# Values ahead of the attention's steps, projection and second norm eight steps in: a block of attention and slot experts on eight cores

### What is the reference?

```python
mod = (_silu(L0_c) @ L0_wmod).reshape(L0_c.shape[0], 6, 1, -1)
sa, ca, ga, sb, cb, gb = (mod[:, 0], mod[:, 1], mod[:, 2], mod[:, 3], mod[:, 4], mod[:, 5])
ga = (2 * (ga >= 0) - 1) * jnp.maximum(jnp.abs(ga), 0.25)
...
h = _layernorm(x, axis=-1) * (1 + ca) + sa
x = x + ga * _L0_attn_ref(h, w_qkv, proj, w_out, b_out)   # 7 wide windows, 8 heads of 128, 64 features
h = _layernorm(x, axis=-1) * (1 + cb) + sb
x = x + gb * _L0_ffn_ref(h, ...)                          # 8 experts of 512 slots, hidden 4096
```

### What does the change do?

All 17 value tiles are made in the loop ahead of the steps, and the value weight is no longer stored and read back. The value weight is loaded right behind `ca`'s weights into a raw copy and scaled from there, piece by piece, into the weight that the products read; tile 0 starts piece by piece too. `sa` and the shift row come in the middle of the loop, so the first nine value tiles are evicted without the row, and GpSimd adds it to them. The loads of the later weights wait for tiles of x, and the folds start at tile 11. In the steps, the projections are placed by the list `PS`: tile 0 in step 8, one tile a step to step 11, two a step from 12 to 16, one in 17 and 18; norm and turn follow one and two steps behind. The modulation rows of the second norm move to steps 0, 3, 5 and 7, `w_out` is scaled in steps 3 to 6, and the squares of the first eight slot tiles move from steps 1 to 8 to steps 6 to 13.

```diff
@@ -25,8 +25,12 @@
...
 NA = 17
-NV = 13
+NV = 17
 NS = 21
+DB = 9
+F0 = 11
+PS = (8, 9, 10, 11, 12, 12, 13, 13, 14, 14, 15, 15, 16, 16, 17, 18)
+CS_AT = {0: 0, 3: 1, 5: 2, 7: 3}
...
+def tiles(s, after):
+    return [t for t in range(NT) if PS[t] + after == s]
...
-                for n in range(4):
-                    e.dma_start(xr[n][:], dr["x"][n * 128:(n + 1) * 128, :]
-                                ).then_inc(xr_in[n], 16)
                 e.dma_start(ident_bf[:], dr["ident_bf"][:]).then_inc(id_in, 16)
+                for n in range(2):
+                    e.dma_start(xr[n], dr["x"][n * 128:(n + 1) * 128, :]).then_inc(xr_in[n], 16)
+                e.wait_ge(ca_in[1], 16)
...
                 e.wait_ge(wv_in[2], 16)
-                for n in range(4, NT + 4):
+                for n in range(4, NT):
...
                 for t in range(NT):
-                    if t == 8 and NV < NA:
-                        e.wait_ge(g_mm, G_NO[("qk", 3, 7)] + 1)
-                        e.wait_ge(wv_st, 16)
-                        e.dma_start(wqk, dr["wv_sp"][:]).then_inc(wv2_in, 16)
                     e.wait_ge(g_ev, G_NO[("p", t, 1)] + 1)
...
-                    if t < 5:
-                        load_slots(t + 3)
+                    if t < 6:
+                        load_slots(t + 2)
...
+                for p in range(4):
+                    e.dma_start(wv_raw[:, p * 2048:(p + 1) * 2048],
+                                dr["wv"][:, p * 2048:(p + 1) * 2048]).then_inc(wv_in[p], 16)
+                e.wait_ge(xr_in[1], 32)
                 for h in range(2):
-                    e.dma_start(sa_w[h][:, 0:4096], dr["wmod"][0, h]).then_inc(sa_in[h], 16)
-                for p in range(4):
-                    e.dma_start(wvo[:, p * 2048:(p + 1) * 2048],
-                                dr["wv"][:, p * 2048:(p + 1) * 2048]).then_inc(wv_in[p], 16)
+                    e.dma_start(sa_w[h], dr["wmod"][0, h]).then_inc(sa_in[h], 16)
+                e.wait_ge(xr_in[3], 32)
                 for p in range(4):
                     e.dma_start(wkT[:, p * 2048:(p + 1) * 2048],
                                 dr["wkT"][:, p * 2048:(p + 1) * 2048]).then_inc(wk_in, 16)
+                e.wait_ge(xr_in[3], 48)
...
+                def add_bv(i):
+                    e.wait_ge(v_ev, 2 * i + 2)
+                    e.tensor_tensor(v_at(i, 0, D), v_at(i, 0, D), bv_rep[:], ALU.add
+                                    ).then_inc(va_ok, 1)
+
+                e.wait_ge(bv_ok, 2)
+                e.wait_ge(n_ok, NT)
+                for i in range(5):
+                    add_bv(i)
                 e.wait_ge(v_mm, 2 * NV)
                 for p in range(4):
                     e.dma_start(wvo[:, p * 2048:(p + 1) * 2048],
                                 dr["w_out"][:, p * 2048:(p + 1) * 2048]).then_inc(wo_in, 16)
+                e.wait_ge(f_mm, 16)
+                e.dma_start(cs_kp, dr["wmod"][4, 1].rearrange("p (f n) -> p f n", n=1024)
+                            ).then_inc(cs_in[1], 16)
+                for h in range(2):
+                    e.dma_start(cs_xr[h], dr["wmod"][3, h]).then_inc(cs_in[2 + h], 16)
+                for i in range(5, DB):
+                    add_bv(i)
...
+                    for t in tiles(s, 0):
+                        add_gab(t)
...
+                    bk = [fb[2 * (i % 2) + half][:, 0:512] for half in range(2)]
+                    if i == 0:
+                        for j in range(DJ):
+                            e.wait_ge(wv_ok, j + 1)
+                            for half in range(2):
+                                c = j * D + half * 512
+                                mm = e.matmul(bk[half], xn_fm[:, j * N:j * N + 128],
+                                              wvo[:, c:c + 512], start=(j == 0),
+                                              stop=(j == DJ - 1))
+                                if j == DJ - 1:
+                                    mm.then_inc(v_mm, 1)
+                        return
                     for half in range(2):
...
+                def shift_values():
+                    e.wait_ge(sa_ok, 1)
+                    for j in range(DJ):
+                        for half in range(2):
+                            mm = e.matmul(fb[6 + half][:, 0:512],
+                                          sa_rep[:, j * 128:(j + 1) * 128],
+                                          wv_raw[:, j * D + half * 512:j * D + half * 512 + 512],
+                                          start=(j == 0), stop=(j == DJ - 1))
+                    mm.then_inc(bv_mm, 1)
...
-                e.wait_ge(sa_in[0], 16)
-                col_mod(sa_w, sa_in[1], fb[0])
-                e.wait_ge(sa_ok, 1)
...
-                e.wait_ge(wv_ok, DJ)
-                for i in range(max(NV, NT - 1)):
+                for i in range(F0 + 9):
...
+                    if i == 7:
+                        e.wait_ge(sa_in[0], 16)
+                        col_mod(sa_w, sa_in[1], fb[5][:, 8:16])
+                    if i == 8:
+                        shift_values()
+                    if i == F0:
                         e.wait_ge(bv_ok, 2)
-                    if 7 <= i < 15:
-                        bias(2 * (i - 7))
-                        bias(2 * (i - 7) + 1)
-                    if 6 <= i < 14:
-                        fold(2 * (i - 6))
-                        fold(2 * (i - 6) + 1)
+                    if F0 + 1 <= i:
...
+                    if s in CS_AT:
+                        k = CS_AT[s]
+                        row_mod(("cs", k), (flat(cs_ah), in_kphi, flat(cs_xr[0]),
+                                            flat(cs_xr[1]))[k], cs_in[k], 16)
...
-                    if 3 <= s < 3 + NT:
-                        project(s - 3, 0)
+                    for t in tiles(s, 0)[0:1]:
+                        project(t, 0)
                     if 1 <= s <= NA:
                         denom(s - 1, 1)
-                    if 3 <= s < 3 + NT:
-                        project(s - 3, 1)
-                    if s >= 5:
-                        turn_xn(s - 5)
+                    for t in tiles(s, 0)[0:1]:
+                        project(t, 1)
+                    for t in tiles(s, 0)[1:2]:
+                        project(t, 0)
+                        project(t, 1)
+                    for t in tiles(s, 2):
+                        turn_xn(t)
...
+                def scale_wv(j):
+                    e.wait_ge(wv_in[j // 2], 16)
+                    e.tensor_scalar(wvo[:, j * D:(j + 1) * D], wv_raw[:, j * D:(j + 1) * D],
+                                    oneca[:, j:j + 1], None, ALU.mult).then_inc(wv_ok, 1)
+
+                e.wait_ge(ca_ok, 1)
+                scale_wv(0)
+                scale_wv(1)
                 stats(2)
                 aggr(2)
+                scale_wv(2)
+                scale_wv(3)
                 stats(3)
...
+                for i in range(F0 + 9):
                     for half in range(2 if i < NV else 0):
                         e.wait_ge(v_mm, 2 * i + half + 1)
-                        e.tensor_tensor(v_at(i, half * 512, (half + 1) * 512),
-                                        fb[2 * (i % 2) + half][:, 0:512],
-                                        bv_rep[:, half * 512:(half + 1) * 512], ALU.add
-                                        ).then_inc(v_ev, 1)
+                        vh = v_at(i, half * 512, (half + 1) * 512)
+                        if i < DB:
+                            e.tensor_copy(vh, fb[2 * (i % 2) + half][:, 0:512]).then_inc(v_ev, 1)
+                        else:
+                            if i == DB and half == 0:
+                                e.wait_ge(bv_ok, 2)
+                            e.tensor_tensor(vh, fb[2 * (i % 2) + half][:, 0:512],
+                                            bv_rep[:, half * 512:(half + 1) * 512], ALU.add
+                                            ).then_inc(v_ev, 1)
                     if i + 3 < NT:
                         norm1(i + 3)
...
+                    for t in tiles(s, 2):
+                        floor2(t)
+                    for t in tiles(s, 1):
+                        mean2(t)
+                    for t in tiles(s, 1):
+                        center2(t)
...
+                    for t in tiles(s, 1):
+                        scale2(t)
...
+                    for t in tiles(s, 0):
+                        project_evict(t, 0)
+                        project_evict(t, 1)
...
-                    if 1 <= s < 9:
-                        e.wait_ge(sx_in, 16 * s)
+                    if 6 <= s < 14:
+                        e.wait_ge(sx_in, 16 * (s - 5))
                         e.activation(se_x, se_x, AF.Square, scale=1.0 / 32,
-                                     accum_out=ssq_se[:, s - 1:s]).then_inc(se_sq, 1)
```

(127 more changed lines are left out.)

210 lines of the change are left out of this document (84 added, 126 removed).

### Where does the old version spend its time?

The page is one execution under the profiler, slowest core; times in us unless marked ns, Lnnn a source line. Parts: engine busy times, 40 slices in busy tenths (PEclk is TensorE's granted clock), DMA queues, the critical chain, the costliest instruction groups (busy, mean ns, idle before and its releaser), DMA issues.

```text
span 1949.7 us, 24760 instructions; the slowest of 8 cores (1936.7 to 1949.7 us)
## 1 busy us (share of the span) xinstructions
PE 1845.6 (95%) x9490; PEld 864.1 (44%) x9490; DVE 757.3 (39%) x897; ACT 565.0 (29%) x873; POOL 154.0 (8%) x177
## 2 busy tenths in 40 slices
PE   2788996999999999999999999999999999999999
PEld 1343443444444444444444444444444444444444
DVE  2466898575565565200100010000000001169994
ACT  1143876544433343120211203021120303213221
POOL 2015543000000000000000000000000000000000
PEclk9889999899999999999999999999999999999999
DMA  9976444766899952430001000000001003367752
GB/s 172 216 190 123 163 162 108 201 182 180 191 185 194 206 146 105 151 130 12 33 6 38 1 26 18 17 27 12 33 6 38 1 16 135 108 208 246 234 189 74
DMA packets 71058, 218.54 MB, mean 112 GB/s; under 512 B 5664, under 2 KB 35744, under 8 KB 61600
## 3 DMA queue, kind: packets, MB, share of 16 engines
q1 hardware_dynamic: 54176, 150.36, 22.7%
q0 software_dynamic: 16768, 66.61, 18.9%
HBM read 197.04 MB, written 78.64 MB: 141 GB/s over the span
## 4 chain that ended last, share of the span: by engine, by line
PE 73%; DMA 5%; DVE 2%; ACT 1%; issue 1%; DVEq 0%; SPq 0%; ACTq 0%
PE bank L1307 23%; PE bank L1328 23%; PE bank L1374 9%; PE bank L1288 9%; PE bank L1263 8%; DMA rm_rep<-slot_embeds 4%; DMA xn_tm<-L_sp 1%; PE bank L1275 1%; DVE z_sl L1503 1%; PE bank L1361 1%; ACT reg_h L1619 0%; DVE reg_a L1467 0%; DVEq L1457 0%; DVE m_run L1452 0%; ACT rm_rep L1631 0%
## 5 line engine op out<-in xcount | busy, mean ns | idle before, releaser
L1660 ACT ACTIVATE reg_h<-bank 128x512 bf16<-128x512 f32 x256 | 152.8, 597 | 719.4 <-PE bank L1307 719.4
L1488 DVE TENSOR_TENSOR reg_e<-bank,gb_rep 128x512 bf16<-128x512 f32 x56 | 36.1, 686 | 690.3 <-PE bank L1328 690.3
L1263 PE MATMUL bank<-xn_fm,reg_h 128*128 128x512 bf16 x1024 | 228.6, 382 | 2.4 <-PEq L303 1.6
L1288 PE MATMUL bank<-reg_a,xn_tm 128*128 128x512 bf16 x1024 | 225.7, 379 | 1.6 <-DVE gb_rep L1537 1.1
L1328 PE MATMUL bank<-reg_a,reg_h 128*128 128x512 bf16 x1024 | 226.2, 379 | 0.0
L1328 PE MATMUL bank<-xn_tm,reg_h 128*128 128x512 bf16 x1024 | 226.2, 379 | 0.0
L1307 PE MATMUL bank<-reg_s,reg_f 128*128 128x512 bf16 x1024 | 222.6, 379 | 0.2 <-DVE reg_s L1477 0.2
L1307 PE MATMUL bank<-reg_s,xn_fm 128*128 128x512 bf16 x1024 | 222.5, 379 | 0.0
L1263 PEld LDWEIGHTS bank<-xn_fm,reg_h 128*128 128x128 bf16 x1024 | 100.5, 98 | 124.4 <-issue 6.5
L1307 PEld LDWEIGHTS bank<-reg_s,xn_fm 128*128 128x128 bf16 x1024 | 100.1, 98 | 121.2 <-issue 0.6
L1328 PEld LDWEIGHTS bank<-reg_a,reg_h 128*128 128x128 bf16 x1024 | 100.3, 98 | 120.8
(11 more groups left out here) (191 smaller groups left out, 1663.9 us busy)
## 6 DMA issues: line engine op xcount, KB each, us to landing
L_sp<-reg_h SPq DMA_DIRECT2D x32, 1024.0 KB, 9.9
xn_tm<-L_sp SPq DMA_DIRECT2D x20, 1024.0 KB, 12.6
xr<-x SPq DMA_DIRECT2D x28, 512.0 KB, 5.0
rm_rep<-slot_embeds SPq DMA_DIRECT2D x24, 512.0 KB, 15.4
w_bf<-w POOLq DMA_DIRECT2D x24, 512.0 KB, 22.2
x_sp<-xr SPq DMA_DIRECT2D x16, 512.0 KB, 3.1
reg_h<-se_t POOLq DMA_DIRECT2D x8, 1024.0 KB, 14.1
reg_a<-x_sp POOLq DMA_DIRECT2D x16, 512.0 KB, 6.3
```

The lines of the kernel that those rows point to most:

```text
L1263: mm = e.matmul(bank[nb][:, 0:512], se_g[(i // 4) % 2][:, c:c + 128], xn_fm[:, j * N + nb * 512:j * N + (nb + 1) * 512], start=(j == 0), s ...
L1288: mm = e.matmul(bank[6 + n % 2][:, 0:512], xn_tm[:, nt * D + dt * 128:nt * D + (dt + 1) * 128], a_tm[q % 2][:, nt * 512:(nt + 1) * 512], s ...
L1660: e.activation(reg_h[:, hc * 512:(hc + 1) * 512], bank[u % 4][:, 0:512], AF.Gelu).then_inc(h_act, 1)
```

### How long did it take before?

| What | Before |
|---|---|
| Time, median of three runs (lowest to highest) | 1954.68 us (1950.53 to 1965.37) |
| Profiled execution: time, span of its slowest core | 1951.23 us, 1949.7 us |
| Cores of that execution | 1936.7 to 1949.7 us |
| TensorE busy | 1845.6 us, 95% of the span |
| VectorE, ScalarE, GpSimd busy | 757.3, 565.0, 154.0 us |
| First logits product ("moe") | 345.74 us |

### What was predicted before the run?

Behind the first 346 of 1950 us TensorE was taken as busy nearly throughout, so ending that stretch earlier ends the kernel earlier; front -14, steps -4, bias adds +4, slot tiles +8 sum to -6, from 1954.7 to about 1948 us (1931 to 1964).

### Faster or slower?

The edit cost 2.7% of the run time.

The changed kernel took 2015.64 us (median of four executions, 2005.05 to 2333.29) against 1959.41 us (four executions, 1950.53 to 1965.37) of the kernel before on the same chips. The ratio is 1.0273, 95% interval 1.018 to 1.0365: 2.7% slower, some 53 us. The profiled execution took 2005.05 us; its slowest core's span is 2003.5 us, against 1949.7 us before.

The account below looks back on a forecast made before the run.

Parts of the forecast that it names:

- The forecast for the front: Ahead of the steps: query and key products start near 125 us instead of 139.39, -14 us.
- values 16 us earlier: Start of the kernel: value weight pieces in and values begun near 38 us instead of 54.49, -16 us.
- no gaps between value tiles: From 54.5 to 139.4 us: about half of TensorE's 18 us of gaps should go, -9 us.
- The four bias adds: GpSimd's queue just ahead of the first feature minimum: four adds of about 2.35 us each, +4 us.
- the sum for the steps: Slots, 139.4 to 345.7 us: VectorE sets most steps and loses only eight late value evictions, -4 us net.
- early steps that become TensorE's: Steps before step 12: TensorE sets their time instead of VectorE, a gain within the -4 us.
- double steps that "give most of it back": From step 12: two projections and two norms in one step return most of the early gain, leaving -4 us.
- +8 for slot tiles: End of steps 8 to 11: ScalarE's slot tile asked for one step later, 3.8 us landing partly covered, 2 us a step.
- the way to the slower side: Double steps and slot waits serial on VectorE and ScalarE: 3 us in each of nine steps, +27; near 1975 us; over 1% slower 0.12.

### Why was the prediction wrong?

**The main cause of the measured outcome** is the new place of the projection and the second norm, from step 8 on and two tiles a step from step 12 (a double step). With the new front alone, and these left where they were, the kernel took 0.9958 of the time before (0.9941 to 0.9974); with them moved it took 1.0273. The move, with the modulation rows, the scaling of `w_out` and the squares of slot tiles that moved along, costs about 3.2%, some 62 us, and undoes a gain of about 8.

**What was right.** The forecast for the front held: query and key products near 125 us instead of 139.39, measured 124.72. It came by the terms that were named: values 16 us earlier (the second value tile starts at 44.33 us instead of 59.83), and loads in an order in which the value weight and the tiles of x are not held up, hence no gaps between value tiles. The four bias adds in GpSimd's queue in front of the first feature minimum were put at 4 us: TensorE waited 4.51 us. That the size came out is in part luck. VectorE's addition of 8 columns, which ScalarE's first exponential needs, took 9.17 us beside these adds instead of 0.17, so the exponentials began behind them too; and beside the five adds before them two of VectorE's scalings took 8.38 us instead of 0.59 and TensorE then waited 4.93 us, which no term had. Carried to the end, the front alone gave 10.5 us at the first logits.

**What failed** is the sum for the steps: -4 us for early steps that become TensorE's and double steps that "give most of it back". It counted VectorE's busy time (167.33 of 206.30 us before), and took it that the other engines overlap. With +4 for the bias adds and +8 for slot tiles, the stretch from the query and key products to the first logits was to grow by 8 us; it grew by 68.6, from 206.35 to 274.98. Measured, steps 0 to 7 did fall from 72.7 to 46.6 us, 26 us; but from step 8 to the logits the time rose from 110.0 to 196.7 us, 87 us. A double step was not VectorE's busy sum. In the timeline it is a chain: center, square, variance, center, variance, root, logarithm, sum on TensorE, projection, eviction, one after the other, up to 22.0 us against the 9.5 to 12.3 us of the same steps before. With the projections gone from the early steps, VectorE was busy for only 57 of 78 us there; later TensorE was busy for 110 of 197 us and waited for the norms. Before, each step had a share of both, and from step 8 to the logits TensorE was busy for 87 and VectorE for 96 of 110 us: one engine's work hid behind the other's.

**The parts**, at the first logits, which came 64.5 us later with the move than with the front alone:

- The slot tiles, asked for behind the projection of the very step that squares them: 21.0 us of the first logits' delay went when they were asked for a step earlier. The prediction had this mechanism, at 2 us a step and 8 us in all. It was mis-sized: none of the landing was covered, tiles landed in 5.4 us instead of the 3.8 us read before, next to the transfers of x issued just ahead, and ScalarE was idle before the request left, too. It stood idle for 8.4, 6.3, 4.2 and 4.9 us at the end of steps 8 to 11, with the next step's exponentials and squares behind.
- The doubles: with one projection a step on top of the earlier requests, another 19.3 us went. A part of this was not foreseen at all: in a double step GpSimd adds the bias to two tiles, 5.6 us, just when VectorE centers the second tile, which took 3.46 us instead of 1.29, with 2.29 us instead of 0.21 for a variance of one column. With that add reduced to 8 of 1,024 columns in the changed kernel, both were back at 1.28 and 0.21 us, and the first logits came 20.5 us earlier. This overlaps with the doubles' 19.3 us and isn't to be added to it; single steps still pay for the add, at 2.46 us for the scaling.
- The late start: 24.2 us remain between single steps with early slot loads and the front alone. With the single steps the last window's step came 15.9 us earlier (282.82 instead of 298.67 us), but the way from there to the first logits took 76.6 us instead of 36.6: the projections of eight tiles stood there instead of three, with their norms, and TensorE was busy for only 51% of that time, VectorE for 73%. So the early steps gained less than the end lost. That the lost overlap is what makes the end so long is argued from these windows; no run took it apart.

**A rival that fell.** TensorE's largest wait, 56.6 us, was for ScalarE's logarithm of the scores' sums, which stood behind the norm's roots. With the logarithm put first in its step the kernel became 20 us slower, not faster: the squares were then late, and TensorE waited 42.6 us for the projections' banks and still 22.8 for the logarithm. The largest wait named the place where the chain shows, not what makes it long.

The prediction named the way to the slower side, the double steps running one after the other, but at 3 us a step and 1975 us, and gave a loss of over 1% a chance of 0.12. Steps 12 to 15 took 18.3 to 22.0 us, 6 to 12 us more than before. TensorE's work does not explain that: in steps 13 to 15 its weight loads rose only from 176 to 192, as a late value tile stood beside each projection before. It was busy for 34.45 us at a mean clock of 0.78 instead of 26.89 at full clock, and idle for 29.0 us instead of 2.7.

### What carries over to other kernels?

When two kinds of work with different limits share a loop, count each step's chain from engine to engine, not only the busiest engine's sum: work taken out of steps that were balanced makes the one half TensorE's and the other a chain, and two tiles in one step lengthen the chain. A load that is used at the end of a step is better asked for in the step before, as moving the use means moving the request: here that was worth 21 us. Test the parts of a large change alone: here one half was a gain that the other hid.

### What did the runs show of the hardware?

In the double steps the times of VectorE and GpSimd fit turns by whole instructions. In step 13 of the changed kernel GpSimd's two adds ran from 282.68 to 288.30 us, VectorE's centering from 282.71 to 286.10 and its one-column variance from 286.03 to 288.32. An add alone takes 2.35 us and a centering 1.28; two adds at 2.35 leave 0.9 of the 5.6 us, most of a centering. So the centering fits between the adds, and a variance of one column waits out the whole second add. The Trainium skill's page "SBUF — State Buffer", section "Who interferes with whom", says that a VectorE instruction with two inputs in SBUF contends with a GpSimd instruction that reads SBUF, and that one with at most one such input, outside the two-port modes, does not. The trace agrees on the first, with 3.39 us for a centering instead of 1.29, and back to 1.28 without the add. It agrees on the second where VectorE evicts from PSUM, with one operand in SBUF: beside GpSimd's bias adds, at 108.00 and 109.72 us, the evictions kept 0.69 us.

Turns are not the rule, though. Ahead of the first features VectorE's addition of 8 columns, with one tensor in SBUF, ran from 124.77 to 133.94 us, 9.17 us instead of 0.17, while GpSimd ended the issue of two loads and then ran four adds from 125.46 to 133.90 us; two weight scalings took 8.38 us instead of 0.59 beside the adds ahead of them. There VectorE waited out the whole row of adds. What sets the two cases apart, no run shows.

The granted clock fell with the waits: its mean was 0.77 from step 12 to the logits in the changed kernel, a mixture of its two levels of 2.4 and 1.2 GHz, with TensorE idle for 5 to 9 us in each double step; it was 0.95 from step 8 to the logits in the front alone, where TensorE's longest wait was 5.5 us. A half projection, 1.89 us ahead of the wait, took 2.97 and 3.19 us behind it in steps 9 and 10, so idle time on the chain made TensorE's own part of it longer. The granted clock was at its upper level ahead of the wait of 4.46 us in step 10 and at its lower one behind it:

```profile
232.87:234.76 1.89, 1.89 (x11) 0.68 (x8) 0.00 (x0) 0.60 (x1) 0.00 (x0) 1.00 0.31 126
240.00:242.99 2.99, 2.99 (x8) 1.03 (x8) 2.24 (x4) 2.19 (x4) 2.99 (x2) 0.50 0.02 5
```
